# First attention: gate logs of the next chunk and the outputs' scale at a chunk step's end, and states between two halves of the scan

### What does this kernel compute?

```python
q, k, v = x @ Wq, x @ Wk, x @ Wv
gk = jax.nn.log_sigmoid(x @ Wgk1 @ Wgk2 + bgk2) / 16
G = jnp.cumsum(gk, axis=-2)                 # inside a chunk of 64 tokens
qg, k_intra = q * jnp.exp(G) * scale, k * jnp.exp(-G)
kg, g_last = k * jnp.exp(G[-1:] - G), jnp.exp(G[-1])
A = jnp.where(tril, qg @ k_intra.T, 0.0)
o = A @ v + qg @ S                          # S: state before the chunk
S = S * g_last[:, None] + kg.T @ v
o = o * jax.lax.rsqrt(jnp.mean(o * o, -1) + 1e-5) * gnw
o = (o * silu(x @ Wg)) @ Wo
```

### Which lines change?

The gate's second product and the gate logs of block t+1 are done in part 2 of step t, the product between the queries' and the keys' products, from step 6 on; before, they were done in part 0 of step t+1. The mean of the squared outputs and the outputs' scale of block t-3 are done at the end of step t, from step 7 on; before, in part 0 of step t+1. The table that ScalarE loaded ahead at a step's end is loaded there by the gate logs. VectorE's scan is cut into two halves of 512 columns, at every step, and the states are computed between them.

```diff
@@ -221,7 +221,7 @@
 
         gate1, gate1_hi, gate1_lo = sig("gate1"), sig("gate1_hi"), sig("gate1_lo")
         silu, silu_done = sig("silu_mm"), sig("silu_done")
-        gate2, gate2_ln, decay = sig("gate2", 2), sig("gate2_ln", 4), sig("decay", 3)
+        gate2, gate2_ln, decay = sig("gate2", 2), sig("gate2_ln", 4), sig("decay", 4)
         pn, p_ends = sig("exp_decay", 2), sig("chunk_ends")
         qk, qk_mul = sig("qk", 4), sig("qk_scaled", 4)
         vv, v_moved = sig("v"), sig("v_moved", 2)
@@ -455,9 +455,9 @@
                         i = mm(k[:, 256 * h:256 * h + 256], Wgk2b[0:82, 128 * hh:128 * hh + 128], G[0:82, :])
                     i.then_inc(gate2.sem, 1)
 
-            def queries_keys(b):
+            def queries_keys(b, half):
                 cols = slice(256 * b, 256 * b + 256)
-                for n in range(4):
+                for n in (2 * half, 2 * half + 1):
                     k = bank(("qk", b, n), qk_mul.at(b, n))
                     if b == 0 and n % 2 == 0:
                         eng.wait_ge(*ld[("wq", "wk")[n // 2]].at(0))
@@ -545,9 +545,9 @@
                 def at(b):
                     return 0 <= b < NB
                 if part == 0:
-                    if at(t - 4):
+                    if at(t - 4) and t <= OUTPUTS_EARLY:
                         output_means(t - 4)
-                    if at(t):
+                    if t < OUTPUTS_EARLY and at(t):
                         gate_out(t)
                     if at(t - 3):
                         key_values(t - 3)
@@ -567,9 +567,15 @@
                     if at(t - 3) and t < OUTPUTS_EARLY:
                         outputs(t - 3)
                     if at(t - 1):
-                        queries_keys(t - 1)
+                        queries_keys(t - 1, 0)
+                    if t + 1 >= OUTPUTS_EARLY and at(t + 1):
+                        gate_out(t + 1)
+                    if at(t - 1):
+                        queries_keys(t - 1, 1)
                     if at(t - 4):
                         project(t - 4)
+                    if at(t - 3) and t >= OUTPUTS_EARLY:
+                        output_means(t - 3)
 
 
             which = {}
@@ -1011,10 +1017,12 @@
                 else:
                     if at(t - 3):
                         outputs_squared(t - 3)
-                    if t in TICKS and t + 1 in TICKS[TICKS.index(t):TICKS.index(t) + 2]:
-                        table(EXP_LN)
+                    if t + 1 >= OUTPUTS_EARLY and at(t + 1):
+                        gate_logs(t + 1)
                     if at(t - 4):
                         attended(t - 4)
+                    if at(t - 3) and t >= OUTPUTS_EARLY:
+                        outputs_scale(t - 3)
 
 
             def hi(l, g):
@@ -1425,13 +1433,14 @@
                     es = e[:, 512 * hp:512 * hp + 512]
                     stt(es, psum[6 + hp][:, :], 0.0, es, ALU.min, ALU.subtract).then_inc(decay.sem, 1)
 
-            def decays(b):
-
-                e = bufE[b % 2]
+            def decays(b, half):
+
+                cs = slice(512 * half, 512 * half + 512)
                 if b == 0:
                     eng.wait_ge(*set_pool.at(0, 5))
                 eng.wait_ge(*decay.at(b, 1))
-                eng.tensor_tensor_scan(e, smask, e, 0.0, ALU.mult, ALU.add).then_inc(decay.sem, 1)
+                e = bufE[b % 2][:, cs]
+                eng.tensor_tensor_scan(e, smask[:, cs], e, 0.0, ALU.mult, ALU.add).then_inc(decay.sem, 1)
 
             def masked(b):
                 eng.wait_ge(*att.at(b))
@@ -1489,9 +1498,11 @@
                     return 0 <= b < NB
                 if part == 0:
                     if at(t - 1):
-                        decays(t - 1)
+                        decays(t - 1, 0)
                     if at(t - 3):
                         states(t - 3)
+                    if at(t - 1):
+                        decays(t - 1, 1)
                     if at(t - 4) and t >= OUTPUTS_EARLY:
                         gated(t - 4)
                 elif part == 1:
```

### What does the profiler show before the change?

How to read it: one execution, slowest core, us unless ns; L and a number is a source line. 1 busy time by engine, 2 the same in 40 slices (tenths; PEclk the granted TensorE clock), 3 DMA queues, 4 the chain that set the end, 5 groups by cost and what they waited for, 6 DMA issues and landing times.

```text
span 1009.0 us, 22840 instructions
## 1 busy us (share of the span) xinstructions
PE 751.8 (75%) x8916; PEld 607.1 (60%) x8916; DVE 635.1 (63%) x1121; ACT 639.8 (63%) x1207; POOL 444.6 (44%) x461
## 2 busy tenths in 40 slices
PE   3866787999999994268863884877797797887650
PEld 3645667888888894245542552655675675765630
DVE  7677655666666552887667665555666656657437
ACT  4456646866767453655641654776788789688666
POOL 3156882343443444100004776143565556456522
PEclk9978879999999998577885998887997988888775
DMA  9711211110111112600002432010111111010062
GB/s 310 288 40 58 77 56 46 33 44 28 44 43 39 43 41 62 161 1 2 1 1 103 139 114 86 23 28 27 33 39 38 33 35 41 28 38 22 19 181 84
DMA packets 62364, 63.88 MB, mean 63 GB/s; under 512 B 7378, under 2 KB 52322, under 8 KB 62132
## 3 DMA queue, kind: packets, MB, share of 16 engines
q1 hardware_dynamic: 53300, 43.99, 14.9%
q0 software_dynamic: 8960, 18.43, 5.6%
HBM read 31.84 MB, written 30.55 MB: 62 GB/s over the span
## 4 chain that ended last, share of the span: by engine, by line
PE 35%; ACT 17%; issue 17%; DVE 15%; POOL 12%; DMA 2%; SPq 0%; POOLq 0%; ACTq 0%; DVEq 0%
POOL xs L1778 10%; PE bank L660 4%; ACT L837 4%; PE bank L466 3%; PE bank L646 3%; ACT arena L1158 2%; PE bank L742 2%; PE bank L689 2%; ACT arena L1071 2%; DVE arena L1434 2%; ACT arena L1056 2%; ACT arena L1057 1%; PE bank L388 1%; PE bank L754 1%; PE bank L630 1%
## 5 line engine op out<-in xcount | busy, mean ns | idle before, releaser
L1795 POOL DMA_INDIRECT ys<-arena x152 | 160.9, 1059 | 224.9 <-ACT arena L1087 74.1
L1778 POOL DMA_INDIRECT xs<-arena x128 | 131.2, 1025 | 58.2 <-issue 34.6
L1651 DVE TENSOR_REDUCE arena<-bank 128x2 bf16<-128x512 f32 (+1 forms) x192 | 119.0, 683 | 40.5 <-PE bank L715 40.5
L1158 ACT ACTIVATE arena<-bank 128x512 f32<-128x512 f32 x192 | 98.9, 604 | 52.6 <-PE bank L742 50.7
L630 PE MATMUL bank<-arena 128*128 128x128 bf16 x608 | 119.8, 221 | 8.5 <-DVE arena L1460 5.7
L631 PE MATMUL bank<-arena 128*128 128x128 bf16 x608 | 119.6, 221 | 0.0
L632 PE MATMUL bank<-arena 128*128 128x128 bf16 x608 | 119.5, 220 | 0.0
L837 ACT ACT_TABLE_LOAD x72 | 92.4, 1283 | 1.3
L1639 DVE SCALAR_TENSOR_TENSOR arena<-arena,bank 128x512 bf16<-128x512 bf16 x64 | 46.3, 746 | 68.7 <-ACT arena L1131 67.1
L466 PE MATMUL bank<-arena 128*128 128x256 f32 x256 | 69.1, 430 | 3.8 <-DVE arena L1418 3.8
L630 PEld LDWEIGHTS bank<-arena 128*128 x608 | 60.5, 99 | 13.7 <-issue 8.7
(11 more groups left out here) (217 smaller groups left out, 1958.9 us busy)
## 6 DMA issues: line engine op xcount, KB each, us to landing
xs<-arena SPq DMA_DIRECT2D x19, 516.0 KB, 8.6
arena<-xs SPq DMA_DIRECT2D x38, 258.0 KB, 2.8
arena<-ys SPq DMA_DIRECT2D x32, 256.0 KB, 5.1
arena<-in_MF SPq DMA_DIRECT2D x8, 512.0 KB, 4.0
ys<-arena POOLq DMA_INDIRECT x152
arena<-in_x SPq DMA_DIRECT2D x8, 256.0 KB, 5.5
arena<-in_W SPq DMA_DIRECT2D x8, 256.0 KB, 3.0
xs<-arena POOLq DMA_INDIRECT x128, 2.4
```

What stands on the lines that cost most here:

```text
L1158: act(PT[kt_][:, i, gs[0]:gs[0] + len(gs), :], bank_of["s2", b, n, i][:, :].rearrange("p (g q) -> p g q", q=w), ACT.Exp, scale=8 ** -0.5). ...
L1651: red(negM[b % 2][:, u, 32 * i + gs[0]:32 * i + gs[0] + len(gs)], kv_, op=ALU.max, negate=True).then_inc(m_max.sem, 1)
L1778: eng.indirect_dma_start(xs[l][:, :], bass.IndirectOffsetOnAxis(ap=slot_i[l][:, m:m + 1], axis=0), xrow[:, t, :], None).then_inc(rows_move ...
L1795: eng.indirect_dma_start(ys[l][:, :], bass.IndirectOffsetOnAxis(ap=yid[g % 4][:, j:j + 1], axis=0), y[:, 128 * j:128 * j + 128], None).the ...
```

### How long did it take before?

| | |
|---|---|
| median of 3 runs | 1014.69 us (1012.44 to 2368.77) |
| the profiled execution's own time | 1010.81 us |
| its span | 1009.0 us |
| mean granted clock of TensorE, share of full speed | 0.865 |
| busy over the span: TensorE, VectorE, ScalarE, GpSimd | 751.8, 635.1, 639.8, 444.6 us |
| TensorE busy from 150 to 250, 250 to 350, 350 to 400 us | 91.78, 94.78, 39.87 us |
| ScalarE busy in the same stretches | 68.48, 66.09, 21.72 us |
| VectorE busy in the same stretches | 64.72, 62.57, 19.73 us |

### What was expected?

TensorE was taken to bound 155 to 400 us, busy 94.8 of 100 us from 250 to 350. Losses of 9.6 us, less 2.5, about 2 and perhaps 1, gave about 4 us slower: 1018 us, range 1006 to 1025.

### What happened to the run time?

The edit cost 1.0% of the run time.

The changed kernel takes 1025.76 us (median of 9 runs, 1019.19 to 1027.08) against 1014.86 us for the kernel before (median of 10): the ratio is 1.0103, with an interval from 1.0083 to 1.0124. It is slower, by about 10.5 us by the ratio. The profiled executions are 8.9 us apart by their spans, 1009.0 and 1017.9 us, so the traces hold most of the difference.

A forecast was written before the change was run, and what follows sets the result against it.

The forecast's parts named there:

- The five groups that follow a step directly: Expert groups directly after a chunk step, while gate logs remain: states about 1.2 us later, so 1.2 us lost each.
- the copy was to come 2.3 us later: ScalarE's copy of the turned tokens, behind gate logs and outputs' scale: at 6.8 us from the first queries' product, not 4.53.
- Three groups without a chunk step: Expert groups with no chunk step: TensorE waits some 1.2 us in each for the turned tokens' bank.
- The turned keys' 2.5 us: TensorE's waits for ScalarE's tanh before the turned keys, 2.5 us in 3 waits, were to come back.
- the states' waits in the other groups: TensorE's waits for the states in groups other than the five: about 2 us to come back.
- The stage was to begin 1 us earlier: Start of the stage with the expert groups: perhaps 1 us to come back.
- The way to "not slower": Turned tokens' delay hides behind the first two experts' products; waits go, nothing replaces them: 1007 us; no separate chance given.
- half a scan, 1.14 us: VectorE's states pass half of a 2.28 us scan, taking 1.14 us off the 2.3 us delay.

The follow-up runs named there:

- the short logs: Changed kernel with the exponential and logarithm of the gate logs of blocks 7 to 15 over 8 columns instead of 1024: 1015.47 us.

### Why was the prediction right in its main mechanism and wrong in its size?

The main cause of the measured 1.0% is the order on ScalarE: the gate logs and the outputs' scale together now stand ahead of the copy of the next group's turned tokens. The copy comes 1.9 to 2.5 us later, it holds up VectorE, and VectorE frees late two banks that TensorE needs: the states' bank, which comes free with the fourth operation on the states, and the tokens' bank, which comes free with the low part of the turned tokens. In the stage from the turning of tokens at the end of step 7 to the first fetch of the expert groups' stored results, TensorE waited 15.2 us for banks instead of 8.2. Turning the tokens earlier, so that ScalarE copies them first, with all else of the change in place, brought the time from 1025.76 to 1012.33 us; leaving out most of the gate logs' arithmetic, with no order changed, brought it to 1015.47 us. Neither piece makes the loss alone: with the split scan and the gate logs moved but the scale put back the kernel took 1009.45 us, with the scale moved and the logs put back (and the logarithm's table loaded ahead at every step's end) 1008.73 us.

The Trainium skill, in PSUM — Partial Sum Buffer, section "Engine vs sequencer instructions", says that "ScalarE/VectorE/GpSimdE queues are strict FIFO". The trace agrees: the tokens were turned at 175.9 us, and their copy began at 177.53 us, behind the last operation of the scale.

The prediction said slower, about 4 us net, 1018 us with 1006 to 1025. The direction, the copy, VectorE's chain behind it and the two banks were as the trace shows them. The size was not; 1025.76 us lies just outside the range. Its terms, one by one:

- The five groups that follow a step directly were to lose 1.2 us each, 6.0 us, because the copy was to come 2.3 us later. They waited 1.90, 1.29, 1.29, 1.29 and 1.28 us for the states' bank instead of 0.50 us each: 4.6 us more. Counted from the first queries' product, the copy began 7.05 us on in step 7 and 6.41 us on in steps 9, 10 and 12, against 4.5 us before: 2.5 and 1.9 us later.
- Three groups without a chunk step were to wait 1.2 us each for the tokens' bank, 3.6 us. Those three waited 0.70 us each. But two more, behind steps 15 and 16, waited 1.36 us each: no gate logs are left there, so nothing loads the logarithm's table early, and the load itself stands ahead of the scale and the copy. Together 4.8 us. This step failed in its count. ScalarE at the end of step 15, after:

```profile
337.72 0.38 ACT L998 ACTIVATE arena<-bank 128x256 f32<-128x256 f32 x1 [4.41 <-PE bank L541]
338.12 1.28 ACT L843 ACT_TABLE_LOAD   x1
339.42 0.48 ACT L992 ACTIVATE arena<-bank,arena 128x256 f32<-128x256 f32 x1
339.93 0.42 ACT L994 ACTIVATE arena<-arena 128x256 f32<-128x256 f32 x1
340.25 0.58 ACT L1034 ACTIVATE arena<-bank 128x512 bf16<-128x512 f32 x1
```

- The turned keys' 2.5 us came back, as said. Of the states' waits in the other groups 1.2 us came back, where 2 were put down; and two single waits near the end of the stage that the sum did not have cost 1.4 us (0.8 and 0.6).
- The stage was to begin 1 us earlier. It did not. In the changed kernel's trace step 7 ends 1.9 us later, at 175.28 instead of 173.42 us; with the short logs it ends at 173.03, and that kernel was 2.0 us ahead of the changed one already at 148 us, when their work had been the same. So neither a gain nor a loss is shown there.
- A fall of TensorE's clock was put at nothing, without a reason, and this is the step that failed by being absent. After the wait of 1.90 us the granted clock fell from 1.00 to 0.50 and was back at 1.00 from 186 us on. Step 8 took 2.94 us longer than before, of which the longer wait explains 1.40; the rest, 1.5 us, is put down to the fall. In step 9, where the clock stayed at 1.00, nothing is left over: 0.77 us longer, with a wait longer by 0.79.

Without the gain at the start, the prediction's sum for the stage was about 5.1 us; the stage grew by 8.5 (235.0 against 226.5 us). The missing 3.4 us are, within 0.1, the fall of the clock (1.5), the two single waits (1.4), the tokens' bank (1.2) and the states' waits in the other groups (0.8), less 1.4 us that the five groups did not lose. Put another way, the waits (7.0 us more) and the fall (1.5) make 8.5 us. This closes for the whole stage, not for each step: step 15 has 0.8 us more of waits and took only 0.2 us longer.

The ratio of the medians gives some 2 us more than the stage. The traces do not place that: the profiled execution of the changed kernel, 1019.77 us, is among the shortest of its runs. Two executions with a mean granted clock of 0.861 took 1019.19 and 1019.77 us, the ten others, with 0.855 to 0.857, from 1024.20 to 1027.31 us; where in the kernel their clock was lower is not recorded.

The way to "not slower" that was named, that the tokens' delay would hide behind the first two experts' products, is nearly what happened to each move alone: TensorE waited 0.2 us for the tokens' bank with the logs moved, and not at all with the scale moved. With both moved it did not hold.

The split scan was booked as half a scan, 1.14 us, in every step. With the two moves it is worth about that much (with the scan whole again the five groups waited 2.96 and four times 2.35 us for the states' bank, 1.06 us more each, and the kernel took 1031.20 us); alone it is worth nothing (1014.42 us), because the turned keys then wait for the tanh instead.

### What carries over to other kernels?

Before work is moved into an engine's idle time, list what stands behind it in that engine's queue, follow the first of these to the buffer that the bottleneck waits for, and compare the sum of all that is moved with the slack there: two moves that each, with the split scan, left the kernel no slower (1009.45 and 1008.73 us) lost 10.5 us together. When the slack is used up, moving the small operation that opens the buffer to the front is one remedy; here that turned 1025.76 into 1012.33 us. Moving one of the two pieces back did no worse. A step in which the moved work is absent deserves its own look, since a table load that was hidden can come to stand in the open.

### What did the runs show of the hardware?

A short wait of TensorE can be followed by a cost of its own. In the changed kernel TensorE was busy 18.00 of the 18 us from 160 to 178 us with its clock at 1.00; the wait of 1.90 us that ended at 181.27 was followed by a fall to 0.50, and the step took 1.5 us longer than the wait explains. With the scan whole, the waits were up to 2.96 us and the clock fell twice, each time at the end of a wait of 2.35 us; this is one of them, a wait that ended at 198.57 us:

```profile
196.00:197.00 1.00, 0.22 (x4) 0.04 (x1) 1.00 (x1) 0.60 (x1) 0.88 (x1) 1.00 0.20 66
197.00:198.00 1.00, 0.00 (x0) 0.00 (x0) 0.93 (x4) 0.00 (x0) 1.00 (x1) 1.00 0.00 0
...
199.00:200.00 1.00, 1.00 (x11) 1.00 (x10) 0.74 (x2) 0.00 (x0) 0.00 (x0) 0.50 0.57 138
200.00:201.00 1.00, 1.00 (x13) 1.00 (x11) 0.00 (x0) 0.00 (x0) 0.00 (x0) 0.50 0.44 126
```

The same kernel's wait of 2.96 us and two others of 2.35 us were not followed by a fall, so a wait of that length does not always come with one; and in the six other kernels, whose waits for the two banks stayed at 1.4 us or less, the clock held at 1.00 from 160 us until the last groups. That the waits brought the falls is read from their order in time; no run changed the one without the other. The Trainium skill, in TensorE: Matmul & The Clock Gate, section "Part 1: The HAM clock gate", names two rates, 1.2 and 2.4 GHz; these rows, at 0.50 and 1.00 of full speed, agree.

Cutting a scan of 1024 columns in two costs little: 2.29 us whole (mean of 16), twice 1.25 us in halves (mean of 32, in the kernel with nothing but the scan cut), 0.2 us more.
